# Gate and up of the first two chunks in two halves of 256 tokens, the first half among the last x1 transposes

**Profile.** The page is one execution under the profiler, slowest core; times in us unless marked ns, Lnnn a source line. Parts: engine busy times, 40 slices in busy tenths (PEclk is TensorE's granted clock), DMA queues, the critical chain, the costliest instruction groups (busy, mean ns, idle before and its releaser), DMA issues.

```text
span 1222.8 us, 18475 instructions
## 1 busy us (share of the span) xinstructions
PE 1196.3 (98%) x5936; PEld 627.9 (51%) x5936; DVE 987.2 (81%) x1981; ACT 671.8 (55%) x1395; POOL 308.1 (25%) x730
## 2 busy tenths in 40 slices
PE   7989899999999999999999999999999999999997
PEld 6878454455444554455444444454445444454443
DVE  7998799998999999996998779966996789845231
ACT  6863553577456753576446653565346544465342
POOL 0014212052123422052122412152213313132101
PEclk9999899999999999999999999999999999999999
DMA  7777410323103420313103310311121311010000
GB/s 237 233 191 151 156 30 14 139 65 127 35 27 130 141 57 12 104 53 104 35 19 104 96 36 10 104 61 61 35 86 35 104 27 36 27 52 1 1 35 35
DMA packets 51866, 91.81 MB, mean 75 GB/s; under 512 B 8896, under 2 KB 28608, under 8 KB 50880
## 3 DMA queue, kind: packets, MB, share of 16 engines
q1 hardware_dynamic: 50048, 86.01, 21.9%
q0 software_dynamic: 1728, 4.72, 2.2%
HBM read 65.99 MB, written 25.19 MB: 75 GB/s over the span
## 4 chain that ended last, share of the span: by engine, by line
PE 80%; DVE 8%; issue 4%; POOL 3%; ACT 3%; DMA 2%; SPq 0%; DVEq 0%; POOLq 0%; ACTq 0%
PE ps_gate L614 13%; PE ps_up L614 13%; PE ps_up L615 13%; PE ps_gate L615 13%; PE ps_down L633 11%; PE ps_down L632 11%; PE ps_y L597 2%; PE ps_x L579 2%; DVE l L1207 2%; DVE h L1207 1%; DVE hid L1207 1%; PE ps_x L558 1%; PE ps_down L783 1%; POOL rs L1136 1%; ACT junk_r L878 1%
## 5 line engine op out<-in xcount | busy, mean ns | idle before, releaser
L614 PE MATMUL ps_gate<-x_hi,w 128*128 128x512 f16 x768 | 292.2, 381 | 1.6 <-DVE x_lo L1388 1.6
L614 PE MATMUL ps_up<-x_hi,w 128*128 128x512 f16 x768 | 292.0, 380 | 0.5 <-DVE h_f L1603 0.5
L615 PE MATMUL ps_gate<-x_lo,w 128*128 128x512 f16 x768 | 292.1, 380 | 0.0
L615 PE MATMUL ps_up<-x_lo,w 128*128 128x512 f16 x768 | 291.7, 380 | 0.0
L632 PE MATMUL ps_down<-w,hid 128*128 128x512 f16 x768 | 291.1, 379 | 0.5 <-DVE hid L1590 0.3
L633 PE MATMUL ps_down<-w,hid 128*128 128x512 f16 x768 | 291.1, 379 | 0.0
L1080 ACT ACTIVATE h_f<-ps_gate 128x512 f32<-128x512 f32 x192 | 114.2, 595 | 266.5 <-PE ps_gate L615 265.4
L1603 DVE SCALAR_TENSOR_TENSOR h_f<-ps_up,h_f 128x512 f32<-128x512 f32 x192 | 131.9, 688 | 120.1 <-PE ps_up L615 112.1
L1072 ACT ACTIVATE hid<-h_f 128x512 f16<-128x512 f32 x192 | 119.7, 624 | 29.3 <-DVE h_f L1603 29.0
L1590 DVE TENSOR_TENSOR hid<-h_f,hid 128x512 f16<-128x512 f32 x192 | 130.7, 681 | 0.6 <-ACT hid L1072 0.3
L614 PEld LDWEIGHTS ps_up<-x_hi,w 128*128 128x128 f16 x768 | 75.3, 98 | 92.2 <-issue 1.1
(11 more groups left out here) (239 smaller groups left out, 1743.0 us busy)
## 6 DMA issues: line engine op xcount, KB each, us to landing
xt<-x_tok SPq DMA_DIRECT2D x64, 256.0 KB, 2.7
out<-x SPq DMA_DIRECT2D x64, 256.0 KB, 2.1
xa<-x_chan SPq DMA_DIRECT2D x28, 515.0 KB, 6.6
xb<-x_chan SPq DMA_DIRECT2D x7, 2060.0 KB, 8.7
w<-weights POOLq DMA_DIRECT2D x12, 384.0 KB, 9.3
att<-den SPq DMA_DIRECT2D x32, 129.5 KB, 2.7
q_in<-q_scratch SPq DMA_DIRECT2D x7, 518.0 KB, 4.3
h_in<-h_scratch SPq DMA_DIRECT2D x7, 518.0 KB, 5.8
```

The lines of the kernel that those rows point to most:

```text
L614: pe.matmul(ps_gu[k % 2][g][:, :], w, x1_hi[:, b, c, :], start=(c == 0), stop=False)
L615: mm = pe.matmul(ps_gu[k % 2][g][:, :], w, x1_lo[:, b, c, :], start=False, stop=(c == NC - 1))
```

**Starting point.**

| | before |
|---|---|
| time, median of 3 runs | 1227.29 us (1227.18 to 1227.74) |
| the profiled execution | 1224.58 us, span 1222.8 us, mean granted clock 0.995 |
| PE busy | 1196.3 us, 98% of the span |
| DVE busy | 987.2 us, 81% |
| ACT busy | 671.8 us, 55% |
| GpSimd (POOL) busy | 308.1 us, 25% |

**Reference program.**

```python
mix = layer_norm(x + synth(linear_attention(low2), highs), gamma, beta)
x1 = layernorm(x + mix)
gate = einsum('bsd,hd->bsh', x1, wg); up = einsum('bsd,hd->bsh', x1, wu)
h = silu(gate) * up
out = layernorm(x1 + einsum('bsh,dh->bsd', h, wd))
```

**Change tried.** A new function `gate_up_half` computes gate or up of one chunk for half of a block (256 tokens, so 8 matmuls of 256 columns). In the first block chunks 0 and 1 use it for both halves. Their first halves stand in CLOSE_PE: three of the four between the transposes of x1 tiles 2 and 3, the fourth behind those of tile 3. They wait for x1 tiles 0 and 1 only. The second halves stand where `gate_up` of the two chunks stood. The wait for the gate and up weights moves ahead of the first half group. All other blocks and chunks are as before.

```diff
-            ("norm3", 0), ("s", (3, 1)), ("norm3", 1), ("norm3", 2), ("norm3", 3)]
+            ("norm3", 0), ("s", (3, 1)), ("norm3", 1), ("norm3", 2), ("gu", (0, 0, 0)), ("gu", (0, 1, 0)),
+            ("gu", (1, 0, 0)), ("norm3", 3), ("gu", (1, 1, 0))]
...
+            def gate_up_half(at):
+
+                k, g, half = at
+                if half == 0 and (k, g) == (0, 0):
+                    pe.wait_ge(ld_w_gu, 16 * 8)
+                if (k, g) == (0, 0):
+                    pe.wait_ge(x1_hi_ready, DSUB // 2 * (half + 1))
+                    pe.wait_ge(x1_lo_ready, DSUB // 2 * (half + 1))
+                if half == 0:
+                    pe.wait_ge((silu_done, h_mul)[g], k + 1)
+                lo, hi = half * BLK // 2, (half + 1) * BLK // 2
+                for c in range(NC):
+                    w = w16[:, (g * NC + c) * PW + k * P:(g * NC + c) * PW + (k + 1) * P]
+                    pe.matmul(ps_gu[k][g][:, lo:hi], w, x1_hi[:, 0, c, lo:hi], start=(c == 0), stop=False)
+                    mm = pe.matmul(ps_gu[k][g][:, lo:hi], w, x1_lo[:, 0, c, lo:hi], start=False, stop=(c == NC - 1))
+                if half == 1:
+                    mm.then_inc((gate_ready, up_ready)[g], 1)
+
             def gate_up(B, b, k):
+                if first(B) and k < 2:
+                    for g in range(2):
+                        gate_up_half((k, g, 1))
+                    return
                 if k == 0:
...
             for name, n in CLOSE_PE:
                 closing[name](n)
-            pe.wait_ge(ld_w_gu, 16 * 8)
             iterations(pe, body)
```

More of the change, by code:

```diff
@@ L799, in _ @@
                     pro_kv(a - 1)
-            closing = {"attend": pro_attend, "h_conv": h_conv, "low": pro_low_band, "s": pro_s,
+            closing = {"attend": pro_attend, "h_conv": h_conv, "low": pro_low_band, "s": pro_s, "gu": gate_up_half,
                        "norm1": lambda t: norm1(0, 0, t), "norm3": lambda t: norm3(0, 0, t)}
```

**Outcome.** About level: a run takes 0.41% less time than it did.

The changed kernel takes 1221.49 us (median of 6 runs, 1219.60 to 1223.25) against 1227.24 us before (6 runs, 1225.81 to 1227.74): 5.75 us less, a ratio of 0.9959 with a 95% interval of 0.9949 to 0.9969. The profiled execution took 1221.28 us, its span is 1219.5 us.

The account below looks back on a forecast made before the run. PE bounds nearly everywhere (98% busy), except at the seam before the first block. Chunk 2 gains 6.2 us (3.5 moved work, 2.7 clock), DVE 5.4; less 0.2 for transposes: 1227.3 - 5.2 = 1222.1 us, range 1220.9 to 1224.4.

Parts of the forecast that it names:

- each term of the sum: Chunk 2 on PE 6.2 us earlier (3.5 moved work, 2.7 clock), DVE's start 5.4 us earlier, 0.2 us off for transposes.
- the clock: First matmuls of the first block: PE kept busy holds full clock, worth 2.7 us of chunk 2's earlier start.
- The moved work: Half groups of chunks 0 and 1 moved into PE's idle time before the first block, worth 3.5 us.
- The fit into the gap: Three half groups of 0.87 us fill 124.95 to 127.55 us between transposes; the fourth ends near 128.9, before x1_lo.
- the rival in which weight loads set a pace of 0.22 us for 256 columns too: Half groups take 1.7 us, last transposes slip 2.6 us, 1228 us; chance within 0.2% 0.06, slower 0.03.
- a clock that falls all the same: At the first block only the clock still falls, and the kernel takes about 1224.6 us; no separate chance given.
- DVE's start: DVE, next on the path, starts chunk 1 near 134.8 us after ScalarE's silu, 5.4 us earlier; the rest shifts along.
- the 0.2 us taken off for transposes that may slip: Allowance for x1 transposes at the seam before the first block, cutting the gain to 5.2 us.

**Why the prediction was right.**

The prediction was 1222.1 us (range 1220.9 to 1224.4), 5.2 us less than before. Measured: 1221.49 us, 5.75 us less. The direction and the mechanism held, and each term of the sum came within 0.3 us.

**The main cause.** In the kernel before, PE sat idle for 5.5 of the 6.8 us from 123.0 to 129.79 us, between the opening stage and the first block: it waited 1.50 us and 2.39 us ahead of the last two groups of x1 transposes and 1.62 us ahead of the first gate matmul. The granted clock fell to 0.50 at about 128.6 us and stayed there until 135.4 us, far into the first matmuls. The change puts four half groups of matmuls into this stretch. That gives two gains of about equal size. With the matmuls in place as mere filling, and chunks 0 and 1 still computed in full behind them, PE came to chunk 2 2.90 us earlier and the kernel took 3.2 us less: that is the clock. The halves that count as work bring PE's gain to 6.26 us and DVE's to 5.56 us. The moved work is thus 3.36 us on PE, where the prediction had 3.5. With the matmuls in halves but nothing moved, chunk 2 started 15.33 us after the third x1 transpose, as before (15.38): the form of the matmuls is worth nothing that the trace shows.

**The fit into the gap held.** A half group, eight matmuls of 256 columns, was put at 0.87 us, and the first one lasted 0.87 us (127.01 to 127.88 us), a matmul every 0.11 us. The Trainium skill, in "TensorE: Matmul & The Clock Gate", section "Back-to-back issue gap", gives an isolated matmul of N columns a gap of N / 2.4 + 2.5 ns at the full clock. By this an estimate for 256 columns is 109 ns, and the stream of weight loads and matmuls here keeps that gap. The same section of the Trainium skill gives such streams about 131 ns at 512 columns; here they came every 0.22 us (187.94 and 188.16 us in the kernel before), and the measurement decides. So the rival in which weight loads set a pace of 0.22 us for 256 columns too did not happen. Its price of 1228 us was not added up: with the last transposes 2.6 us later and half groups of 1.7 us, the prediction's own terms put chunk 2 near 139.7 us, as before, and the time near 1227 us. The last transposes started 3.09 us after the third one, against 3.01 before.

**The clock held.** The granted clock stayed at 1.00 (its level of 2.4 GHz) in every window from 126 to 138 us, where in the kernel before it was at 0.50 (1.2 GHz) for 6.8 us. Priced at 2.7 us, it measured 2.9. The prediction's time for a clock that falls all the same, 1224.6 us, left out the 0.2 us that the main sum takes off; with it, it is 1224.8 us. The Trainium skill says in the same page, section "What's actually happening", that "the default state is throttled, and activity releases the throttle"; a fall after near idleness and none with matmuls in the gap agree with that.

**DVE's start decides, and held.** DVE (VectorE) was to start the product of chunk 1 5.4 us earlier, behind ScalarE's silu, although PE gains 6.2. It started 5.56 us earlier, after 1.03 us of waiting for that silu, and 48 us later PE's wait for DVE came 5.54 us earlier. Between the two DVE was busy for all but 0.03 us, in both kernels. Moving 1.4 us of ScalarE's work behind the silu brought DVE's start and that wait forward by another 0.70 us each; the kernel then took 1219.27 us (4 runs).

**The mis-sized term** is the 0.2 us taken off for transposes that may slip. They slipped by 0.08 us, and the x1_lo for which PE waits was no later for it: the second halves began 5.19 us after the third transpose (131.73 - 126.54), the first full gate matmul of before after 5.28 us. Of the other terms, 0.14 us too much for the moved work and 0.2 us too little for the clock nearly cancel.

**What stays open.** From the third transpose on the trace carries the gain: ScalarE's last instruction starts 5.68 us sooner, and a last part of the span that is 0.3 us longer (4.0 against 3.7 us) leaves 5.3 us at the end. No run shows why that part differs. The 5.75 us of the medians is not that exact: the kernel before took 1227.24 us in six runs and 1225.69 us in 25 later ones, so that the measured median came within 0.6 us of the predicted one is in part luck. The opening stage scatters too: in six profiled executions of six kernels the third transpose came anywhere between 124.51 and 127.97 us.

**What to carry to other kernels.**

An idle stretch of PE just ahead of a dense one cost twice here: the idle time, and the slow clock in the dense stretch behind it. Fill it with work that needs only what is already there, by splitting the first matmuls along the tokens, and put that work between the short matmuls rather than behind them: four half groups around the last transposes gave 6.26 us on PE, the same four behind them 2.78, each in one profiled execution. Then ask which engine takes up the gain next; here DVE was busy without a break for 48 us after, and 1.4 us of ScalarE's work ahead of one silu held back 0.7 us of it.

**What had not been expected of the hardware.**

With the half groups behind the last transposes, the granted clock fell in the midst of dense matmuls: PE had worked without a break since 130.99 us, and from about 132.0 us the 256-column matmuls came every 0.21 us instead of 0.11. What PE had done before (it was busy for 1.1 of the 5 us up to 131 us) is a possible reason; no run separates it from others. The clock was full again near 135.5 us, 4.5 us after PE's dense work began. In the kernel before, where dense work began at 129.79 us, it took until 135.4 us, 5.6 us. The low clock lasted about 3.4 us instead of 6.8. That dense work started earlier ends the low clock earlier is not shown by this: it is one execution of each kernel, and stretches of low clock come and go between executions of the same code. In the opening stage the mean granted clock from 86 to 92 us was 0.72 in two of the six profiled executions and 1.00 in the other four, and one of those two had no such stretch between 110 and 120 us, where the other five had one.

Part of the scatter of the opening stage, up to 3.5 us among the six executions, lies at such a place: the two executions with the low clock from 86 to 92 us fell back by 1.8 and 1.9 us against the kernel before between 84 and 102 us. Differences of up to 1.7 us stand there after the first 16 us already; their cause is open. The timed runs of the kernel before show the same link. In the 25 later ones, the six with a mean granted clock of 0.996 had spans of 1221.3 to 1222.3 us, and the two with 0.993 and 0.992 had 1225.0 and 1226.1 us. Places counted from a fixed instruction behind the opening stage, as the third x1 transpose here, agreed within 0.05 us between the kernel before and the one with matmuls in halves alone, whose medians differ by 0.9 us.
